# Attention with routed experts: peaks over twelve slots and three banks, value products by quad

### What does this kernel compute?

```python
x = x + attention(layernorm(x), ctx)        # 32 batches, 100 tokens x 256, 361 keys, 16 heads of 16
y = layernorm(x)
vals, idx = top_k(y @ router_w.T + router_b, 2)      # 16 experts
pos = rank of the token among those of its expert    # kept if pos < capacity (500)
gates = softmax(vals) * kept; gates /= gates.sum() + 1e-9
x = x + sum over the two of gates * (gelu(packed[e] @ w1[e] + b1[e]) @ w2[e] + b2[e])
```

### Which lines change?

The order of the step is rewritten. The 16 peaks are given out over all twelve slots and three banks (the third is taken from the scores, which keep two). The value products run by quad, three key tiles in a row. The step begins at slot 9 of the batch before; the turn of the peaks moves to the next step, three slots ahead of the scores. Loads are issued first in SyncE's step. The gate's small vector instructions are fewer and move from the gate stage to the route stage; the places of both kinds are added in one instruction.

```diff
-LAG = dict(project=1, values=2, peak=3, attend=4, output=5, route=6, gate=7)
+LAG = dict(project=1, values=2, valued=3, peak=3, peaked=4, attend=4, attended=5, output=5, route=6, gate=7)
+PEAK_BANKS = 3
...
-        peak_ps = ps("peak_ps", [P, 2, 512])
-        score_ps = [ps(f"score_ps{i}", [P, 512]) for i in range(len(KEY_TILES))]
+        peak_ps = ps("peak_ps", [P, PEAK_BANKS, 512])
+        score_ps = [ps(f"score_ps{i}", [P, 512]) for i in range(2)]
...
+        def peak_bank(batch, place):
+            return peak_ps[:, (2 * batch + place) % PEAK_BANKS]
...
                 def load(st):
                     if r >= NB:
-                        if st.i is None:
-                            sp.wait_ge(S["xn"], r - NB + 1)
-                            sp.wait_ge(S["ctx_l"], r - NB + 1)
-                        sp.wait_ge(S["resid"], st.value(r - NB + 1))
+                        sp.wait_ge(S["ctx_l"], st.value(r - NB + 1))
...
# ScalarE: step
+                    exp_chunk(st, 9, "attended")
+                    values(st, 2, turn[0], "valued")
+                    copy_turned(st, "project", turn[1], xn_t, "xnt_ps", "xnt")
+                    if st.has("peaked"):
+                        b = st.buf("peaked")
+                        st.after("max_ps", "peaked")
+                        nc.scalar.activation(neg_max_t[b][:], peak_bank(b + 1, 2)[0:HEADS, 0:TOK], ACT.Copy).then_inc(S["max_t"], 1)
+                    exp_chunk(st, 10, "attended")
+                    exp_chunk(st, 11, "attended")
...
# VectorE: step
+                    peak(st, 12)
+                    gate_row(st)
+                    peak(st, 13)
+                    gate_part(st)
+                    peak(st, 14)
                     gate_total(st)
...
+                    gate_inverse(st)
+                    peak(st, 15)
+                    gate_share(st)
...
# TensorE
-                    st.after(f"exp{(u - 3) % CHUNKS}", "attend", back=0 if u >= 3 else 1)
+                    st.after(f"exp{(u - 2) % CHUNKS}", stage, back=0 if u >= 2 else 1)
...
-                def product_v(st, u, stage):
+                def product_v(st, quad, stage):
...
+                    st.after(f"exp{3 * quad + 2}", stage)
...
+                    for kt, (k0, n) in enumerate(KEY_TILES):
+                        held = probs[(3 * quad + kt) % RING]
+                        for j in range(4):
+                            last = mm(pv_ps[32 * j:32 * j + 32, quad * TOK:(quad + 1) * TOK], v_ones[b][0:n, kt, 4 * quad + j, :],
+                                      held[0:n, j * TOK:(j + 1) * TOK], start=(kt == 0), stop=(kt == 2))
+                    last.then_inc(S[f"pv{quad}"], 1)
```

More of the change, by code:

```diff
@@ L225, in build @@
                 S[f"{n}{kt}"] = psem(f"e_{n}{kt}")
[L226 to L227 removed]
+        for h in range(HEADS):
+            S[f"peak_ps{h}"], S[f"peak{h}"] = psem(f"e_peak_ps{h}"), psem(f"e_peak{h}")
         for u in range(CHUNKS):
[L229 removed]
+            S[f"score{u}"], S[f"exp{u}"] = psem(f"e_score{u}"), psem(f"e_exp{u}")
+        for q in range(QUADS):
+            S[f"pv{q}"] = psem(f"e_pv{q}")
         class Step:
@@ L454, in step @@
                                                 ALU.add).then_inc(S["resid"], 1)
+                    if st.has("gate"):
+                        b = st.buf("gate")
+                        st.after("xn2b", "gate")
+                        st.after("gate", "gate")
+                        nc.gpsimd.tensor_tensor(scatter_f[b][:], slot[b][:], spill_on[b][:], ALU.add)
+                        pool.drain()
+                        nc.gpsimd.tensor_copy(scatter_row[b][:], scatter_f[b][:])
+                        pool.drain()
+                        for k in range(2):
+                            pool.wait_ge(s_zero, 16 * ZERO_DMAS)
+                            nc.gpsimd.indirect_dma_start(
+                                packed, bass.IndirectOffsetOnAxis(ap=scatter_row[b][:, k:k + 1].bitcast(U32), axis=0),
+                                xn2[b][:, k, :], None).then_inc(s_scatter[b], 16)
                     if st.has("project"):
@@ L464, in step @@
                         b = st.buf("project")
-                        for t in range(KD):
-                            st.after(f"k_h{t}", "project")
-                            st.after(f"k_full{t}", "project")
+                        st.after(f"k_full{KD - 1}", "project")
                         nc.gpsimd.tensor_tensor(k_l[b][:], k_full[:], k_h[b][:].bitcast(F32), ALU.subtract).then_inc(S["k_l"], 1)
[L469 to L485, removed]
                     if st.has("output"):
@@ L511, in _, with exp_chunk @@
                 act.wait_ge(s_const, N_CONST)
-                def exp_chunk(st, u):
-                    if not st.has("attend"):
+                def exp_chunk(st, u, stage):
+                    if not st.has(stage):
                         return
-                    st.after(f"score{u}", "attend")
-                    st.after(f"pv{(u - RING) % CHUNKS}", "attend", back=0 if u >= RING else 1)
+                    st.after(f"score{u}", stage)
+                    if u % 3 == 0:
+                        st.after(f"pv{(u - RING) % CHUNKS // 3}", stage, back=0 if u >= RING else 1)
                     n = KEY_TILES[u % 3][1]
-                    nc.scalar.activation(probs[u % RING][0:n, :], score_ps[u % 3][0:n, 0:4 * TOK], ACT.Exp).then_inc(S[f"exp{u}"], 1)
+                    nc.scalar.activation(probs[u % RING][0:n, :], score_ps[u % 2][0:n, 0:4 * TOK], ACT.Exp).then_inc(S[f"exp{u}"], 1)
                 def copy_turned(st, stage, src, dst, ready, event):
@@ L534, in keys_out @@
                         st.after("k_l", "project", back=1)
[L535 to L540, removed]
+                        nc.scalar.activation(k_h[b][:, t, :], src[:, 0:KEYS_EVEN], ACT.Identity, bias=bk_sb[:, t:t + 1])
@@ L541, in values @@
+                        nc.scalar.activation(k_full[:, t, :], src[:, 0:KEYS_EVEN], ACT.Identity, bias=bk_sb[:, t:t + 1]).then_inc(S[f"k_full{t}"], 1)
+                def values(st, kt, src, stage):
+                    if st.has(stage):
+                        st.after(f"v_ps{kt}", stage)
                         n = KEY_TILES[kt][1]
-                        nc.scalar.activation(v_ones[st.buf("values")][0:n, kt, :, 0:DH],
+                        nc.scalar.activation(v_ones[st.buf(stage)][0:n, kt, :, 0:DH],
@@ L640, in gate_sum @@
-                def gate_sum(st):
-                    if st.has("gate"):
-                        b = st.buf("gate")
-                        st.after("ge", "gate")
-                        nc.vector.tensor_scalar(share["gs"][b][:], share["ge"][b][:], 1.0, None, ALU.add).then_inc(S["gs"], 1)
-                        st.after("spill", "gate")
-                        nc.vector.scalar_tensor_tensor(spill_on[b][:], pos[b][:], float(CAPACITY), spill[b][:], ALU.is_ge, ALU.mult).then_inc(S["spill_on"], 1)
@@ L688, in step @@
-                def step(st):
-                    peak_pair(st, 0)
-                    gate_places(st)
-                    peak_pair(st, 1)
-                    gate_sum(st)
-                    peak_pair(st, 2)
-                    gate_first(st)
+                    b = st.buf("peak")
+                    st.after(f"peak_ps{h}", "peak")
+                    nc.vector.tensor_reduce(neg_max[b][:, h:h + 1], peak_bank(b, h + (h > 1))[0:TOK, 0:KEYS_EVEN], AXIS_X, ALU.max,
+                                            negate=True).then_inc(S[f"peak{h}"], 1)
@@ L695, in step, with stats_in @@
+                def stats_in(st):
                     if st.has("prepare"):
@@ L700, in step, with choose @@
                         nc.vector.bn_aggr(mv[b][:], stat[b][:]).then_inc(S["mv1"], 1)
-                    peak_pair(st, 3)
-                    gate_second(st)
+                def choose(st):
+                    if st.has("route"):
+                        b = st.buf("route")
+                        st.after("lg_ps", "route")
+                        nc.vector.tensor_tensor(logits[b][:], turn[0][0:TOK, 0:EXPERTS], router_bias[:], ALU.add).then_inc(S["lg"], 1)
+                        dve.drain()
+                        nc.vector.max(top8[b][:], logits[b][:])
+                        dve.drain()
+                        nc.vector.max_index(top8_at[b][:], top8[b][:], logits[b][:]).then_inc(S["top8_at"], 1)
+                        st.after("top8_at", "route")
+                        nc.vector.tensor_tensor(chosen[b][:], expert_no[0:TOK, :].unsqueeze(1).to_broadcast([TOK, 2, EXPERTS]),
+                                                top8_at[b][:, 0:2].unsqueeze(2).to_broadcast([TOK, 2, EXPERTS]), ALU.is_equal).then_inc(S["chosen"], 1)
@@ new lines, in count @@
+                def count(st):
+                    if st.has("route"):
+                        b = st.buf("route")
+                        st.after("pf_ps", "route")
```

(224 more changed lines are left out.)

242 lines of the change are left out of this document (78 added, 164 removed).

### What does the profiler show before the change?

One profiled execution on the slowest core, in us unless ns is written; L12 is line 12 of the kernel. 1 busy time (PEld: TensorE's weight loads), 2 busy tenths in 40 slices (PEclk: granted clock), 3 DMA queues, 4 the chain that ended last, 5 costly groups with the idle time before them and its releaser, 6 DMA issues. The chain is left out here.

```text
span 1113.0 us, 25390 instructions
## 1 busy us (share of the span) xinstructions
PE 997.7 (90%) x8740; PEld 840.1 (75%) x8740; DVE 680.7 (61%) x1856; ACT 603.3 (54%) x1346; POOL 552.8 (50%) x635
## 2 busy tenths in 40 slices
PE   2677969999999999999999994299999999999993
PEld 2565748788878787878787763289999999889892
DVE  3433547677777777777767666156666565665651
ACT  1444636666666666666666552145555555555551
POOL 4823345666565656565656326303454334543345
PEclk9787979999999999999999997599999999999997
DMA  4556555555555555555555620334556545555433
GB/s 130 143 155 159 157 158 123 144 132 137 131 137 131 137 132 135 131 135 134 133 137 132 187 64 25 98 109 118 159 130 155 144 117 157 137 137 154 119 62 38
DMA packets 139600, 143.32 MB, mean 129 GB/s; under 512 B 44499, under 2 KB 127367, under 8 KB 138532
## 3 DMA queue, kind: packets, MB, share of 16 engines
q1 hardware_dynamic: 108388, 127.27, 42.8%
q0 software_dynamic: 31168, 15.48, 8.8%
HBM read 60.24 MB, written 26.84 MB: 78 GB/s over the span
## 5 line engine op out<-in xcount | busy, mean ns | idle before, releaser
L627 DVE TENSOR_REDUCE neg_max<-peak_ps 100x1 f32<-100x362 f32 x512 | 259.6, 527 | 167.1 <-PE peak_ps L844 161.8
L521 ACT ACTIVATE probs<-score_ps 120x400 f32<-120x400 f32 (+1 forms) x384 | 194.5, 507 | 75.3 <-PE score_ps L828 73.3
L844 PE MATMUL peak_ps<-k_all,q_stack 96*100 96x362 f32 x512 | 204.5, 409 | 3.7 <-DVE neg_max L627 1.8
L1224 ACT ACTIVATE hidden<-hid_ps,b_sb 128x500 f32<-128x500 f32 x128 | 86.6, 677 | 160.3 <-PE hid_ps L1163 145.0
L828 PE MATMUL score_ps<-q_stack,k_all 128*120 128x200 f32 (+1 forms) x768 | 146.8, 273 | 23.5 <-DMA q_stack<-neg_max_t 23.5
L1321 POOL DMA_INDIRECT out_x<-rows_out,token x64 | 143.6, 2243 | 29.0 <-issue 29.0
L828 PEld LDWEIGHTS score_ps<-q_stack,k_all 128*120 128x120 f32 (+1 forms) x768 | 129.2, 186 | 27.1 <-issue 13.6
L864 PE MATMUL pv_ps<-probs,v_ones 120*32 120x100 f32 (+1 forms) x3072 | 146.3, 263 | 0.5 <-ACT o_t L551 0.4
L844 PEld LDWEIGHTS peak_ps<-k_all,q_stack 96*100 96x100 f32 x512 | 86.0, 168 | 50.6 <-issue 23.9
L1316 POOL TENSOR_TENSOR token_f<-spare,tags 125x4 f32<-125x4 f32 x16 | 10.5, 659 | 197.8 <-ACT rows_out L1214 193.5
L1283 DVE TENSOR_TENSOR hid_l<-hidden,hid_h 128x500 fp32r<-128x500 f32 x128 | 85.9, 672 | 33.7 <-ACT hid_h L1226 32.6
(11 more groups left out here) (148 smaller groups left out, 2175.7 us busy)
## 6 DMA issues: line engine op xcount, KB each, us to landing
x_all<-in_w SPq DMA_DIRECT2D x16, 1024.0 KB, 6.1
w_raw<-in_w SPq DMA_DIRECT2D x16, 1024.0 KB, 5.5
q_stack<-q_hl SPq DMA_DIRECT2D x256, 50.0 KB, 2.0
ctx_in<-in_ctx_t SPq DMA_DIRECT2D x32, 362.0 KB, 3.5
k_all<-k_h SPq DMA_DIRECT2D x128, 90.5 KB, 2.2
k_all<-k_l SPq DMA_DIRECT2D x128, 90.5 KB, 2.3
k_all<-k_all SPq DMA_DIRECT2D x32, 362.0 KB, 3.5
packed<-zeros SPq DMA_DIRECT2D x8, 1007.8 KB
```

The costliest lines, as they stand in the source:

```text
L521: nc.scalar.activation(probs[u % RING][0:n, :], score_ps[u % 3][0:n, 0:4 * TOK], ACT.Exp).then_inc(S[f"exp{u}"], 1)
L627: nc.vector.tensor_reduce(neg_max[st.buf("peak")][:, 2 * u + e:2 * u + e + 1], peak_ps[0:TOK, e, 0:KEYS_EVEN], AXIS_X, ALU.max, negate=Tru ...
L844: mm(peak_ps[0:TOK, e, 0:KEYS_EVEN], q_stack[b][0:PART_ROWS, t, p, e, :], k_stack[b][0:PART_ROWS, t, p, :], start=True, stop=True).then_in ...
L1224: nc.scalar.activation(hidden[f % 2][:], hid_ps[f % 2][:, 0:CAPACITY], ACT.Gelu, bias=b1_sb[p][:, f:f + 1]).then_inc(T[f"gelu{f}"], 1)
```

### How long did it take before?

| what | value |
|---|---|
| median of 3 runs | 1120.36 us (1115.77 to 1121.23) |
| profiled execution, its span | 1114.84 us, 1113.0 us |
| TensorE, VectorE, ScalarE, GpSimd busy | 997.7, 680.7, 603.3, 552.8 us |
| scores' idle time ahead, all for the DMA of the shift row | 23.5 us in 4 waits, 10.4 the longest |
| first expert's rows, TensorE's wait for them | 17.5 us |
| one VectorE reduction of a peak | 527 ns, 512 of them |

### What happened to the run time?

Slower: a run takes 5.5% more time than it did.

The changed kernel takes 1182.74 us (median) against 1120.8 us for the kernel before; the ratio is 1.055, 95% interval 1.0509 to 1.0592. One of its four runs took 2224.64 us, for a reason that no trace shows; it counts as a slow run and is left out of the ratio. Forecast were 1106 us and a range of 1078 to 1131. The profiled execution took 1182.6 us, its span 1180.8 us. TensorE is busy for less time (964.1 us against 997.7), yet the end comes later.

What follows compares the result with a forecast made beforehand. The prediction took TensorE to bound the attention stage. From 1120 us it took off 20 for fewer returns, added 10 for the late turn and took off 4 for earlier loads: 1106 us, range 1078 to 1131.

Steps and rivals of the forecast that it cites:

- TensorE sets the pace, 99.35 of 100 us busy: Settled attention stage: TensorE, busy 99.35 of 100 us, is the limit, so only a better order of its products saves time.
- 0.64 us saved per step by eight fewer returns from fp32 to fp32r: TensorE's attention step: 11 returns to fp32r products instead of 19, 0.08 us each, save 0.64 us, some 20 us over 32 steps.
- 0.3 us given back per step by the late turn: Attention step: the peaks' later turn and tight vector work cost 0.3 us per step, 10 us in all.
- Earlier loads return 4 us in the fill: Fill, where scores waited 23.5 us for the shift row: earlier loads save some 4 us.
- The last reductions have little slack: VectorE in the attention step: the last four reductions stand among about 3 us of small vector work, within the 0.3 us charge.
- The slow side named (1133 us, TensorE waiting over 1 us for the late turn and VectorE): Attention stage: TensorE waits over 1 us per step, net 0.4 us times 32, giving 1133 us; chance of slower 0.18.

### Why was the prediction wrong?

- **Main cause.** The change made TensorE's work in a step shorter and the kernel 5.5% slower, because it closed a ring through SyncE's in-order queue. The turn of the peaks was moved behind the next batch's first peak product. The shift row, which a DMA writes from the turned peaks, stands in SyncE's queue ahead of the DMAs that build the stack for the peak product after that. One way round is 2.89 us to the shift issue, 3.00 of loads and store, 11.04 of issues and 3.77 to landing: 20.70 us in the step shown (20.34 us on average, 18.73 before). In steps at full granted clock the ring took 19.3 us, so it alone is longer than the step before; the rest came with the lower clock that followed most of TensorE's waits. With the shift row alone issued by ScalarE a step took 17.86 us and the kernel 1109.64 us instead of 1182.74.
- **TensorE sets the pace, 99.35 of 100 us busy: true of the kernel before, carried over wrongly.** After the change it is busy 86.94 of 100 us. A full engine says what bounds the old order; it does not say that the new order will keep it full.
- **0.64 us saved per step by eight fewer returns from fp32 to fp32r: right in direction, too small.** TensorE's busy time was 0.9935 x 18.73 = 18.6 us a step. With the shift row issued by ScalarE it was 0.923 x 17.86 = 16.5, and in a kernel that also left out half of the DMAs that bring the low parts of queries and keys into the stacks, 16.85. So the new order saves TensorE 1.75 to 2.1 us. Grouping the value products itself was left out of the sum: 24 in a row take 0.65 us, three groups of 8 took 0.93, over four quads 1.1 us. The scores gain too: a pair of them next to value products, on either side, takes 0.30 us to the next start, one between other products of the fp32r kind 0.20, and 7 of the 12 pairs in a step no longer stand next to any. The Trainium skill, "TensorEngine Tiling (Array Packing)", Key Properties, says that a change of tiling mode drains the engine. Value products with 32 columns of weights between products with 96 to 128 may be such changes, and fewer groups did take less time here; but the number type changes at the same places, and no run separates the two.
- **0.3 us given back per step by the late turn: the step that failed.** The forecast followed the turn, its copy and its DMA to the scores, and that path did hold: no score waits for the shift row in the settled stretch. It did not follow the same issue down its own queue, to the stack and the next peak product 0. There TensorE waited 48.7 us in 20 steps, 2.4 us a step, and the step grew by 1.61 us instead of shrinking by 0.34. SyncE's waits for the copy were in the trace of before (50.7 us in 16), and so were the 5 us that each step had to spare; moving the turn used these up and 2.7 us more.
- **Earlier loads return 4 us in the fill: wrong in sign.** The scores' 23.5 us of waits for the shift row are gone, but in the first 210 us TensorE waits 59.2 us ahead of peak products. The first copy comes at 65.8 us instead of 55.1, as the turn of batch 0 now stands behind the first peak product of batch 1. With the turn back at the end of its step it came at 55.4.
- **The last reductions have little slack: not felt in the changed kernel** (one wait of 1.0 us at the turn), but real: with the turn put back to the end of its own step, it waited 1.75 us for them, and that kernel took 1140.57 us in one run.
- **The slow side named (1133 us, TensorE waiting over 1 us for the late turn and VectorE)** had about the right place, not the right path, and was short: the wait was not for the turn or VectorE but for the stack, and a wait of 2.8 us brought 1.5 us of lost time at the lower clock with it.

### What carries over to other kernels?

When an operation moves in one engine's order, follow every in-order queue that waits for it, and ask which later issues stand behind that wait. If one of them feeds work that comes ahead of the moved operation, sum the ring once round and compare it with the step; the busiest engine's share tells nothing of it. A small DMA with a late input belongs in a queue where nothing urgent stands behind it.

### What did the runs show of the hardware?

- Issue time is a resource. The 18 DMAs of one stack take 11.04 us from the first issue to the last, about 0.6 us each, over half a step, while the DMA engines are busy only half the time (0.51). The Trainium skill, "DMA: Bandwidth & Descriptors", Issuing engines are not separate DMA queues, says that starting DMAs on several engines saves only the sequencer's time, which is usually small beside the transfer. Here the order counted more: the issue of one 6.2 KB DMA takes 0.54 us of the queue, but its move to ScalarE took 2.48 us off the step, as the issues behind it no longer waited for its input.
- The granted clock fell behind waits that come once a step, and not every time. After the change, from 200 to 600 us, TensorE worked on at 0.50 behind 16 of 20 waits (1.88 to 3.82 us) and at 1.00 behind the 4 shorter ones (1.18 to 1.47 us). With the turn put back to the end of its own step, all waits at the turn were 1.74 to 1.77 us long, and the clock fell behind 14 of 21, so the length of the wait alone does not tell. With the shift row issued by ScalarE, waits of 1.11 to 1.35 us left the clock at 1.00 from 300 to 500 us. The Trainium skill, "TensorE: Matmul & The Clock Gate", HAM oscillation, describes a loop that falls back to half clock behind the DMA wait of every pass; the trace agrees in part, with 16 of 20 steps, and a fall cost 1.51 us from peak product 0 to score 11 in the step measured.
